# Attention maxima on four row groups, and late modulation weights in the place of the even stacks

### What is the reference?

```python
def attention(x, Wqkv_w, Wqkv_b):            # heads of 32, rotary embedding
    q, k, v = split(einsum('bse,oe->bso', x, Wqkv_w) + Wqkv_b)
    q, k = rotary(q), rotary(k)
    scores = jnp.einsum('bthd,bshd->bhts', q, k / np.sqrt(32)) + causal_mask
    return jnp.einsum('bhts,bshd->bthd', softmax(scores), v)

sa, ca, ga, sb, cb, gb = (silu(c) @ wmod).reshape(6, 512)
ga, gb = floor_of_magnitude(ga, 0.25), floor_of_magnitude(gb, 0.25)
x = x + ga * attention(layernorm(x) * (1 + ca) + sa)
x = x + gb * ffn(layernorm(x) * (1 + cb) + sb)   # top 4 of 32 experts, and 16 small ones
```

### What was edited?

The query and key operands of the maxima get a buffer for each parity of the pair, and each buffer holds the pair's 64 rows twice, on partitions 0 to 63 and 64 to 127. The even unit of a batch reads the first copy, the odd unit the second; pair 0 has one copy and its units all read that. To find room, the stacks of the even pairs lie where the late modulation weights lie, so these are loaded once the last even step's scores are done. In the route stage the blank slot records and the zero rows are one tile, stored by broadcasting DMAs, and eps has a semaphore of its own.

```diff
--- before.py
+++ after.py
@@ -440,14 +440,14 @@
         sb = lambda name, shape, dt=F32: ctx.enter_context(nc.sbuf_tensor(name, shape, dt))
         sem = lambda name: ctx.enter_context(nc.semaphore(name))
         pb = lambda name, shape: ctx.enter_context(nc.psum_tensor(name, shape, F32))
-        ident, v_all, x_all, gate_row, wmod, s_late = (
-            keep[n] for n in ("ident", "v_all", "x_all", "gate_row", "wmod", "late_loaded"))
+        ident, v_all, x_all, gate_row, wmod, s_late, stacks_even = (
+            keep[n] for n in ("ident", "v_all", "x_all", "gate_row", "wmod", "late_loaded", "stacks_even"))
 
         rows = QK_ROWS + 2
-        q_st = [[sb(f"q_st{b}{h}", [rows, T], F32R) for h in range(2)] for b in range(2)]
-        k_st = [[sb(f"k_st{b}{h}", [rows, T], F32R) for h in range(2)] for b in range(2)]
-        q_m = sb("q_m", [P, T], F32R)
-        k_m = sb("k_m", [P, T], F32R)
+        q_st = [stacks_even[0], [sb(f"q_st1{h}", [rows, T], F32R) for h in range(2)]]
+        k_st = [stacks_even[1], [sb(f"k_st1{h}", [rows, T], F32R) for h in range(2)]]
+        q_m = [sb(f"q_m{b}", [P, T], F32R) for b in range(2)]
+        k_m = [sb(f"k_m{b}", [P, T], F32R) for b in range(2)]
         probs = sb("probs", [P, KEEP_P, CH])
         o_t = sb("o_t", [P, 2, CH])
         ident16 = sb("ident16", [P, P], F16)
@@ -502,11 +502,13 @@
                         sp.dma_start(q_st[b][h][rows, :].bitcast(F32), parts[qp, 0, src, :]).then_inc(s_ld[b], 16)
                         sp.dma_start(k_st[b][h][rows, :].bitcast(F32), parts[kp, 1, src, :]).then_inc(s_ld[b], 16)
 
-            def load_max_operands(pair, b, cols, loaded):
+            def load_max_operands(pair, cols, loaded, copies=2):
+
                 src = slice(pair * 2 * DH, (pair + 1) * 2 * DH)
-                rows = slice(2 * DH * b, 2 * DH * (b + 1))
-                sp.dma_start(q_m[rows, cols].bitcast(F32), parts[0, 0, src, cols]).then_inc(loaded, 16)
-                sp.dma_start(k_m[rows, cols].bitcast(F32), parts[0, 1, src, cols]).then_inc(loaded, 16)
+                for copy in range(copies):
+                    rows = slice(2 * DH * copy, 2 * DH * (copy + 1))
+                    sp.dma_start(q_m[pair % 2][rows, cols].bitcast(F32), parts[0, 0, src, cols]).then_inc(loaded, 16)
+                    sp.dma_start(k_m[pair % 2][rows, cols].bitcast(F32), parts[0, 1, src, cols]).then_inc(loaded, 16)
 
             def place_max(pair, b, cq):
 
@@ -530,20 +532,22 @@
                         if not (last and to):
                             place_max(st + to, (s + to) % 2, cq)
                     if (ahead, b) == (0, BATCHES - 1) and st + 2 < PAIRS:
-                        sp.wait_ge(s_max[1], (st + 1) * BATCHES)
-                        load_max_operands(st + 2, s, whole, s_ml[s])
+                        for k in range(2):
+                            sp.wait_ge(s_max[k], (st + 1) * BATCHES)
+                        load_max_operands(st + 2, whole, s_ml[s])
                     if first and n == 0:
-                        load_max_operands(1, 1, whole, s_ml[1])
+                        load_max_operands(1, whole, s_ml[1])
                         load_stack(1, 1)
-                    if first and n == N_S - 1:
+                    if last and n == 0:
+                        sp.wait_ge(s_s, st * N_BLK)
                         wv = d["wmod"].rearrange("(k p) (g n) -> g p k n", p=P, n=D)
                         for i, g in enumerate(GROUPS_2):
                             sp.dma_start(wmod[:, i], wv[g]).then_inc(s_late, 16)
 
-            load_max_operands(0, 0, slice(0, half), s_ml[0])
+            load_max_operands(0, slice(0, half), s_ml[0], copies=1)
             sp.wait_ge(s_ml[0], 32)
             load_stack(0, 0)
-            load_max_operands(0, 0, slice(half, T), s_ml2)
+            load_max_operands(0, slice(half, T), s_ml2, copies=1)
             for b in range(LEAD // 2):
                 for cq in rows_before_first_step(b):
                     place_max(0, 0, cq)
@@ -699,8 +703,9 @@
 
         @block.tensor
         def _(pe):
-            def unit(pair, b, u, first):
+            def unit(pair, u, first):
                 i, c, w = UNITS[u]
+                copy = 0 if first else u % 2
 
                 if not (first and u < 2):
                     pe.wait_ge(s_red, pair * N_U + u - 1)
@@ -710,9 +715,9 @@
                     if pair + to >= 0 and u % 2 == free_columns(u // 2 - 1)[0]:
                         pe.wait_ge(s_rowc, (pair + to) * NCH + cq + 1)
                 for h in range(2):
-                    r = slice((2 * b + h) * DH, (2 * b + h + 1) * DH)
-                    last = nc.tensor.matmul(m_bank[:, u % 2, h, 0:w], q_m[r, i * P:(i + 1) * P],
-                                            k_m[r, c * CH:c * CH + w], start=True, stop=True)
+                    r = slice((2 * copy + h) * DH, (2 * copy + h + 1) * DH)
+                    last = nc.tensor.matmul(m_bank[:, u % 2, h, 0:w], q_m[pair % 2][r, i * P:(i + 1) * P],
+                                            k_m[pair % 2][r, c * CH:c * CH + w], start=True, stop=True)
                 if c < i // 4:
                     last.then_inc(s_max[u % 2], 1)
 
@@ -739,9 +744,9 @@
                 if last and ahead:
                     return
                 if b == 0 and ahead:
-                    pe.wait_ge(s_ml[pair % 2], (pair // 2 + 1) * 32)
+                    pe.wait_ge(s_ml[pair % 2], (pair // 2 + 1) * 64 - 32 * (1 - pair % 2))
                 for u in (2 * b, 2 * b + 1):
-                    unit(pair, pair % 2, u, pair == 0)
+                    unit(pair, u, pair == 0)
                 for u in (2 * b, 2 * b + 1):
                     mask_diagonal(u)
 
@@ -901,8 +906,8 @@
         slot_k = sb("slot_k", [P, TOP, 4])
         slot_i = sb("slot_i", [P, NCH, TOP, 4], I32)
         record = sb("record", [P, TOP, TT, 2], I32)
-        blank = sb("blank", [P, 2, REGION, 2], I32)
-        zero_rows = sb("zero_rows", [P, EMPTY // P, D])
+        blank = sb("blank", [P, 2, SLOT_TILE, 2], I32)
+        zero_row = sb("zero_row", [P, D])
         chunk_max = sb("chunk_max", [P, CHUNKS])
         flags = sb("flags", [P, N_MORE, CHUNKS])
         flag_sum = sb("flag_sum", [P, N_MORE * CHUNKS])
@@ -925,6 +930,8 @@
         s_gw = sem("gate_w_loaded")
         s_cst = sem("constants_set3")
         s_empty = sem("rows_of_empty_slots_set")
+        s_eps = sem("eps_set")
+        s_bz = sem("blank_records_zeroed")
         s_cst2 = sem("constants_set4")
         s_blank = sem("slot_list_blank")
         s_blankz = sem("zero_rows_stored")
@@ -965,13 +972,14 @@
                 load_down(sp, d, keep, b, b)
                 if b == 0:
                     load_chunk(sp, d, keep, 0)
-            sp.wait_ge(s_cst, 5)
-            sp.wait_ge(s_empty, 2)
+            sp.wait_ge(s_empty, 3)
             for parity in range(2):
-                sp.dma_start(d["slots"].rearrange("(c two f) o -> two c (f o)", two=2, f=REGION)[parity],
-                             blank[0:CHUNKS, parity].rearrange("c f o -> c (f o)")).then_inc(s_blank, 16)
+                tile_blank = blank[0:CHUNKS, parity].rearrange("c f o -> c (f o)").unsqueeze(1)
+                sp.dma_start(d["slots"].rearrange("(c two r f) o -> two c r (f o)", two=2, r=REGION // SLOT_TILE,
+                                                  f=SLOT_TILE)[parity],
+                             tile_blank.to_broadcast([CHUNKS, REGION // SLOT_TILE, 2 * SLOT_TILE])).then_inc(s_blank, 16)
             sp.dma_start(d["x_norm"][T:T + EMPTY, :].rearrange("(p j) n -> p j n", p=P),
-                         zero_rows[:, :, :]).then_inc(s_blankz, 16)
+                         zero_row[:, :].unsqueeze(1).to_broadcast([P, EMPTY // P, D])).then_inc(s_blankz, 16)
             out_view = d["out"][0:T, :].rearrange("(t p) n -> p t n", p=P)
             for t0, t1 in ((0, 6), (6, 11), (11, TT)):
                 sp.dma_start(out_view[:, t0:t1], x_all[:, t0:t1]).then_inc(s_oset, 16)
@@ -994,12 +1002,10 @@
 
         @block.gpsimd
         def _(pool):
-            nc.gpsimd.memset(zero_rows[:, :], 0.0).then_inc(s_cst, 1)
+            nc.gpsimd.memset(eps_col[:, :], EPS).then_inc(s_eps, 1)
             nc.gpsimd.memset(ones_h[:, :], 1.0).then_inc(s_cst, 1)
-            nc.gpsimd.memset(eps_col[:, :], EPS).then_inc(s_cst, 1)
             nc.gpsimd.memset(ones_f[:, :], 1.0).then_inc(s_cst, 1)
-            nc.gpsimd.memset(blank[:, :, :, :], 0).then_inc(s_cst, 1)
-            pool.wait_ge(s_cst, 5)
+            pool.wait_ge(s_cst, 2)
 
             nc.gpsimd.affine_select(out=before[:, :], in_=ones_h[:, :], compare_op=ALU.is_gt, fill=0.0,
                                     base=0, pattern=[[1, P]], channel_multiplier=-1).then_inc(s_cst2, 1)
@@ -1016,10 +1022,12 @@
             nc.gpsimd.iota(first_i[:, 0:1], [[0, 1]], base=0, channel_multiplier=1).then_inc(s_cst2, 1)
```

(15 more changed lines are left out.)

### What does the profiler show before the change?

How to read it: one execution, slowest core, us unless ns; L and a number is a source line. 1 busy time by engine, 2 the same in 40 slices (tenths; PEclk the granted TensorE clock), 3 DMA queues, 4 the chain that set the end, 5 groups by cost and what they waited for, 6 DMA issues and landing times. The chain is left out here.

```text
span 1547.2 us, 21389 instructions
## 1 busy us (share of the span) xinstructions
PE 1401.6 (91%) x6865; PEld 854.6 (55%) x6865; DVE 945.4 (61%) x1498; ACT 674.1 (44%) x1216; POOL 513.0 (33%) x518
## 2 busy tenths in 40 slices
PE   8899967999999999999998750499999999999996
PEld 6444423444434343434433640388888888888885
DVE  2777766665656565666641572367667667667764
ACT  2223202555555555555554220354445454445443
POOL 1122120121212121212122377345545545544544
PEclk9999976999999999999999555599999999999998
DMA  9432265161314050503000810366766766776766
GB/s 304 138 109 95 76 151 114 29 164 29 82 29 95 16 110 1 110 16 68 1 2 24 278 56 1 98 145 172 196 189 179 184 163 167 187 199 172 195 166 156
DMA packets 106172, 180.46 MB, mean 117 GB/s; under 512 B 28450, under 2 KB 55586, under 8 KB 101730
## 3 DMA queue, kind: packets, MB, share of 16 engines
q1 hardware_dynamic: 85218, 136.39, 31.2%
q0 software_dynamic: 20896, 43.34, 13.4%
HBM read 131.32 MB, written 48.09 MB: 116 GB/s over the span
## 5 line engine op out<-in xcount | busy, mean ns | idle before, releaser
L637 DVE TENSOR_REDUCE max_part<-m_bank 128x2 f32<-128x1024 f32 (+2 forms) x320 | 326.1, 1061 | 212.5 <-PE m_bank L714 149.6
L620 ACT ACTIVATE probs<-s_bank 128x512 f32<-128x512 f32 (+3 forms) x640 | 307.6, 533 | 268.1 <-PE s_bank L755 266.8
L771 PE MATMUL o_bank<-probs,v_all 128*33 128x512 f32 (+3 forms) x1280 | 266.2, 537 | 0.0
L1372 POOL DMA_INDIRECT out<-y_sb,rows_i x96 | 177.2, 1846 | 182.9 <-DVE y_sb L1485 162.5
L755 PE MATMUL s_bank<-q_st,k_st 98*128 98x512 f32 (+3 forms) x640 | 230.7, 433 | 5.7 <-ACT probs L620 5.6
L755 PEld LDWEIGHTS s_bank<-q_st,k_st 98*128 98x128 f32 x640 | 106.2, 190 | 154.9 <-issue 79.3
L1555 PE MATMUL gu<-x_p,w_gu_p 128*128 128x320 f32 x1152 | 176.5, 311 | 2.8 <-DVE x_p L1455 2.8
L1555 PEld LDWEIGHTS gu<-x_p,w_gu_p 128*128 128x128 f32 x1152 | 173.8, 190 | 7.5 <-DVE x_p L1455 3.0
L589 POOL TENSOR_SCALAR_AFFINE_SELECT probs<-probs 128x256 f32<-128x256 f32 x128 | 52.0, 406 | 298.4 <-ACT probs L620 297.2
L1350 POOL DMA_INDIRECT x_g<-x_norm,rows_g x102 | 107.3, 1052 | 102.3 <-issue 80.1
L714 PE MATMUL m_bank<-k_m,q_m 32*128 32x512 f32 (+3 forms) x640 | 115.3, 434 | 19.0 <-DMA k_m<-qk_parts 10.6
(11 more groups left out here) (178 smaller groups left out, 1858.3 us busy)
## 6 DMA issues: line engine op xcount, KB each, us to landing
w_gu<-in_w_gu SPq DMA_DIRECT2D x35, 768.0 KB, 5.2
q_st<-qk_parts SPq DMA_DIRECT2D x48, 256.0 KB, 7.8
k_st<-qk_parts SPq DMA_DIRECT2D x48, 256.0 KB, 8.7
w_d<-in_w_d SPq DMA_DIRECT2D x35, 256.0 KB, 5.3
w_d<-in_w_d SPq DMA_DIRECT2D x70, 128.0 KB, 5.8
c_gu<-in_w_gu_s SPq DMA_DIRECT2D x17, 512.0 KB, 9.1
qk_parts<-part_hi SPq DMA_DIRECT2D x32, 256.0 KB, 2.5
qk_parts<-part_lo SPq DMA_DIRECT2D x32, 256.0 KB, 2.9
```

What stands on the lines that cost most here:

```text
L620: nc.scalar.activation(probs[:, blk % KEEP_P, q0:], s_bank[:, h, q0:], ACT.Exp, scale=DH ** -0.5).then_inc(s_exp, 1)
L637: nc.vector.tensor_reduce(max_part[:, :, i, c], m_bank[:, u % 2, :, 0:w], AX.X, ALU.max).then_inc(s_red, 1)
L771: last = nc.tensor.matmul(o_bank[64 * h:64 * h + DH + 1, c % 2, q0:], v_all[:, kt + j, 2 * st + h, :], probs[:, (4 * n + 2 * j + h) % KEEP ...
L1372: nc.gpsimd.indirect_dma_start(out=d["out"], out_offset=bass.IndirectOffsetOnAxis(ap=rows_i[b][0:m, j, 0:1], axis=0), in_=y_sb[b][0:m, j, ...
```

### How long did it take before?

| | |
|---|---|
| median of 3 runs | 1549.27 us (1548.85 to 1554.04) |
| the profiled execution, its own time | 1548.91 us |
| its span in the trace | 1547.2 us |
| TensorE busy | 1401.6 us, 91% |
| VectorE busy | 945.4 us, 61% |
| ScalarE busy | 674.1 us, 44% |
| GpSimd busy | 513.0 us, 33% |
| mean granted TensorE clock | 0.935 of full |

### What was predicted before the run?

The prediction took TensorE to set the pace through the attention steps. From 1549.3 us it took 19 us for attention and 2 us for routing, giving 1528 us, range 1518 to 1546.

### Faster or slower?

New time over old: 0.9963, so close to no change.

The changed kernel takes 1542.42 us (median, 1540.68 to 1550.11) against 1548.85 us for the kernel before (1546.7 to 1554.04) on the same chip. The ratio is 0.9963, with a 95% interval of 0.9945 to 0.9981: some 0.4% faster, 6 us, where 21 us were forecast.

A forecast was written before the change was run, and what follows sets the result against it.

The forecast's parts named there:

- What the mechanism was expected to do: Attention maxima batch: two units run on four row groups, saving one pass, about 0.21 us at 512 columns.
- What bounds the kernel there: Attention steps: TensorE, busy 91% of the span, sets the pace; 140 batches gain 25 us, of which 19 us taken.
- The limit that was named: Attention: the second unit waits for VectorE's reductions, 2.36 us a batch; slots of 2.9 us, about one in five, already that long.
- the doubled loads and the later weight load: Attention: doubled operand loads and late weights loaded at the start of the last step cost nothing visible.
- The route stage: Start of routing: standard deviation no longer waits for the large blank memset; 2 to 3 us gained, 2 taken.

### Why was the prediction wrong?

**The main cause.** In attention the length of most slots is set by ScalarE's release of the two score banks, and the maxima batch stands in the shadow of the exponentials. A slot's second score matmul of each head may only overwrite its bank when ScalarE has read it. In a full slot (both key tiles 512 columns wide, nothing but the four maxima matmuls in the batch) the first two exponentials take 1.08 us from 0.53 us on, so the second head's matmul starts 1.67 us into the slot, however short the batch between is. Cutting the batch moved the first head's matmul from 1.33 to 1.18 us and left the second head's and the slot (3.95 and 3.94 us) as they were; 15 of a step's 20 slots kept their length to 0.01 us. So the kernel got 6.4 us faster and not 21: 3.8 us are from attention (seven steps at 0.54 us, an estimate from the five that were measured), and some 3 us from the route stage. Shown by taking ScalarE out of the way: with every exponential cut to half its columns the old kernel's step took 71.78 us and the changed one's 69.15 us, 2.63 us apart, against 73.50 and 72.96 us, 0.54 us apart, with whole ones. The 2.63 us are nearly the 2.7 us a step (19 us by 7) that the forecast counted on. And issuing the four matmuls of each batch twice in the changed kernel left a full slot at 3.95 us.

**What the mechanism was expected to do: right.** It was predicted that matmuls on four row groups run side by side, one pass of a batch saved, 0.21 us at 512 columns. With ScalarE out of the way the batch holds TensorE for 0.44 us instead of 0.66, 0.22 us less, and the slot shrinks by the same 0.22 us. The Trainium skill ("TensorE: Matmul & The Clock Gate", section "The mechanism" of its part on packing small matmuls) says that tiles with different row groups hold their own weights and overlap; the trace agrees, with that 0.22 us. In the changed kernel itself the batch seems to take 0.52 us, because the score matmul behind it is already waiting for the first exponential (its weight load had waited 0.33 us for ScalarE).

**What bounds the kernel there: wrong, and this is the step that failed.** The prediction said that TensorE sets the pace, from its 91% of busy time, and turned most of the saved passes into time: 25 us, less 6 for waits on VectorE, 19 us. Waits on ScalarE were put at nothing. Five steps gave 2.7 us, so seven some 3.8 us. The matmul rows hide the waits: in the kernel before TensorE counts as busy 365.98 of 367.52 us over five steps, because a matmul of 512 columns is drawn some 0.5 us long, though the next can start 0.22 us after it, and that covers a gap of up to 0.3 us behind it. The rows of the scores' weight loads show where to look: waits of 37.6 us on ScalarE are named in those five steps before the change, and 47.2 us after. Not all of that is lost time. With halved exponentials the five steps of the kernel before got 8.6 us shorter. The 0.36 us named before the first head's load cost nothing before the change: a shorter batch alone brought that load forward. The 0.16 us before the second head's load was the wait that held the slot. It was in the trace of the kernel before, in the slot just ahead of the batch at 792.78 us that the prediction read:

```profile
790.91 0.19 PEld L755 LDWEIGHTS s_bank<-q_st,k_st 98*128 98x128 f32 x1 [0.15 <-ACT probs L620]
```

The Trainium skill ("Perfetto Trace Analysis", section "Identifying the Most-Contended Engine") warns that the busy share of matmuls is no good measure of headroom and that of weight loads a better one. The trace agrees: matmuls count as busy for 99.6% of the five steps, though each step got 1.72 us shorter when only ScalarE's work was cut. The weight loads were busy for 149.86 of the 367.52 us.

**The limit that was named was the smaller one.** A discount was made for slots that wait for the reductions on VectorE, with slots of 2.9 us taken as one in five; three of a step's 20 are 2.8 to 2.9 us long. Such waits exist: the maxima's weight loads waited 3.6 us before and 5.5 us after in five steps, where slots are short. They cost more when the four matmuls were issued twice: a step then grew by 1.5 us. They were not what held a full slot.

**Where attention did gain.** Slots whose first tile is 256 columns wide have exponentials of 0.33 us each, so there the batch was the limit. Of a step's 20 slots 4 are of this kind, and they gained 0.06 to 0.15 us each; one of them went from 3.16 to 3.05 us (587.87 to 591.03 before, 591.32 to 594.37 after). A slot in which rows are turned and masked beside the batch also gained, 4.06 to 3.94 us (from 579.92 before, from 583.49 after). These five slots make up the step's 0.54 us. With both units reading the first copy again, and all else as changed, the step was back at 73.52 us: that is what the second copy is worth, and the doubled loads and the later weight load cost the steps nothing, as predicted.

**The route stage: right, and somewhat small.** 2 us were taken, 2 to 3 us reasoned, from a standard deviation that need not wait for a large memset. The standard deviation came 4.4 instead of 10.0 us into the stage, as forecast. The route stage's part alone, put into the kernel before, made it 3.3 us faster (1544.94 against 1548.27 us, ratio 0.9972 [0.9955, 0.9988]), and the first logits matmul comes 18.4 instead of 21.2 us into the stage. It still waits for the end of the late modulation columns, which is why not all of the 5.6 us arrives. About half of the whole gain is this side part of the change: 2.8 us by the traces, 3.3 us by the medians. From the first logits matmul to the end the changed kernel's trace is 0.6 us shorter than the kernel before's and the trace with this part alone 0.2 us longer, so no gain behind that point is shown.

**The range.** It reached up to 1546 us, and the time of 1542.42 us lies inside; the direction was right too. But the forecast of 1528 us had the gain three times too large: 21 us, not 6.

### What carries over to other kernels?

Before a saved TensorE pass is counted as time, follow the next matmul that waits for another engine's release of its PSUM bank, and look for it at the weight loads, not at the matmuls. A gap in front of a weight load that names ScalarE or VectorE may be a floor under everything issued between; it is one if the other engine's work ends just before the load, and not if TensorE's own work does. Here two score banks served one at a time by ScalarE put a floor of 1.67 us under the first part of each full slot, and work placed there was free up to it. To cash a shorter batch one must first lower the floor (shorter exponentials, or more banks) or move other work out of the later part of the slot into the first. With exponentials halved (which changes the result) the shorter batch gave 2.63 us a step; the other ways were not tried.

### What did the runs show of the hardware?

TensorE's granted clock came back to full level at a different time in two profiled executions of nearly the same stretch, and this alone is worth as much as the change in attention. Columns: stretch, then busy time (and count) of PE, PEld, DVE, ACT and POOL, PEclk, DMA share, GB/s; the kernel before, then the changed one:

```profile
250.00:260.00 10.00, 9.46 (x30) 3.94 (x28) 5.99 (x11) 4.60 (x9) 1.62 (x4) 0.50 1.02 213
260.00:270.00 10.00, 10.00 (x50) 4.63 (x50) 5.76 (x6) 6.68 (x13) 0.45 (x2) 0.94 0.36 76
270.00:280.00 10.00, 10.00 (x54) 4.11 (x52) 7.03 (x9) 5.21 (x13) 2.63 (x5) 1.00 0.00 1
```

```profile
250.00:260.00 10.00, 9.15 (x29) 4.37 (x31) 7.21 (x12) 4.61 (x9) 1.63 (x4) 0.50 1.00 211
260.00:270.00 10.00, 10.00 (x32) 3.90 (x30) 4.18 (x4) 4.64 (x9) 0.00 (x0) 0.50 0.97 205
270.00:280.00 10.00, 10.00 (x44) 3.54 (x42) 4.58 (x6) 3.25 (x9) 3.10 (x6) 0.85 0.01 2
```

From 260 to 270 us the kernel before had 0.94 of full speed on average and the changed one 0.50, the lower of the clock's two levels, with TensorE busy all the time in both. The first stretch of attention, from the first operand load to the stack load of step 1, took 115.3 us before and 119.5 us after (211.43 to 330.96). It isn't the change. Counted from where the first stack load went out, the two kernels took 110.5 and 114.8 us. The changed kernel with its four matmuls issued twice took 110.8 us, and with one copy read but everything else as changed 110.4 us. The kernel before with halved exponentials had the late clock too: 0.50 from 260 to 270 us, and 113.4 us. So the profiled execution of the changed kernel, 1547.51 us, is above its median, and its span of 1545.8 us is only 1.4 us under that of the kernel before. The five steps that the comparison rests on lie behind this stretch, at a granted clock of 1.00 in both. What delayed the clock is open.
